# One order of work per stage in a recurrent-attention and expert kernel on one core

## The chip, the core and the metric

The kernel runs on one core of a Trainium2 chip. The time is device microseconds of one execution. The core has four engines for arithmetic, PE (matmul), DVE (vector), ACT (scalar functions) and POOL (general purpose), and a fifth, SP, which here only issues DMAs. Each engine works through its own list of instructions in order; they meet at semaphores. POOL and ACT issue some DMAs too, from their own lists.

## The reference, cut to what matters

```python
xn = layernorm(x)                                   # x: [2, 2048, 128]
n = layernorm(xn, ln1_w, ln1_b)
q = l2norm(silu(n @ Wq)); k = l2norm(silu(n @ Wk)); v = silu(n @ Wv)    # 8 heads of 128
beta, alpha = sigmoid(n @ Wb), sigmoid(n @ Wa)
# delta rule, over t:  S = a_t (S - b_t k_t (k_t S)) + b_t k_t v_t ;  o_t = q_t S
y = xn + o @ Wo
s = y + gelu(layernorm(y, ln2_w, ln2_b) @ W1 + b1) @ W2 + b2
scores = sigmoid(xn @ gate.T)                       # 32 experts in 8 groups
# the best 4 groups by scores + bias, of them the best 6 experts per row
routed = sum over the 6 experts of weight * (silu(xn @ g.T) * (xn @ u.T)) @ d.T
shared = (silu(xn @ sg.T) * (xn @ su.T)) @ sd.T
out = x + s * silu(routed + shared)
```

## The kernel before

The 4096 rows make 32 tiles of 128 rows. Each tile is worked on as two halves of four heads, so there are 64 half-tiles, and the program is a list of slots, one half-tile entering per slot: an even slot takes the first half of a tile, the odd slot after it the second. In slot s PE projects q, k and v of half-tile s (`project_q`, `project_k`, `project_v`, L749, four heads of 128 columns each), ACT applies silu and squares them, DVE sums the squares (`sums`, L1663, once per slot), POOL takes the root (`norms`, L1996 to L2000) and scales k (`scale_k`, kdec, L2006), PE turns q and k (`turn_q`, `turn_k`, L769), ACT copies them (L1226, L1244), and PE makes the two sets of products q·k and k·k for two heads at a time (`products(s, 0)` and `products(s, 1)`, L789 and L790). DVE multiplies the products by the decays (MA, L1688), and with that frees the PSUM banks psA that the next projection writes.

Behind the newest half-tile others are in flight. Three slots later its triangular matrix is inverted, in steps on PE between which DVE or ACT copies: `first_P` (L799), `first_T` (L806), `second_P` (L814), `second_T` (L824), `last_P` (L833), `last_W` (L842); `first_TW`, `second_TW` on DVE write Tm and Wt (L1702 to L1713), `second_Q` and `last_Q` on ACT write Qm (L1248, L1252). Four slots later comes the recurrence: `rec_KS` (L855), `rec_U` (L866), `rec_out` (L876, L877), `rec_dS` (L885) on PE, `rec_S` on DVE (L1735). Six slots later, in even slots for the first tile half and the odd slot after it, the output projection and the feed-forward part of a tile: `fin_x1` (L955), `fin_T` (L961), `fin_w1` (L966), `fin_w2` (L973) on PE, `fin_norm` on DVE (x, L1756), `fin_rsqrt` (L1977, L1979) and `fin_bias` (x1b, L2019) on POOL, gelu on ACT (L1313).

The expert part is laid over this in stages:

- slots 0 to 7, the first slots: the gates, the router and its counts, on all rows;
- slots 7 to 21 (and one last scatter in 22), scatter: POOL writes each row to the places of its six experts, 192 indirect DMAs (L1962) of one tile and one expert choice each; from slot 8 one tile of the shared expert goes through PE in each slot (`shared_T`, `shared_G`, `shared_hT`, `shared_Y`);
- slots 24 to 51, expert: two batches of four 128-row groups per slot through PE (`moe_T`, `moe_G`, `moe_hT`, `moe_Y`);
- slots 54 on, last: POOL gathers six expert rows per row (L1972, six indirect DMAs a tile, two tiles in a slot, into four buffers), DVE weighs and adds them (mixing, L1791);
- from slot 64 on no half-tile enters any more: the drain, in which the rest of the recurrence, the feed-forward part of four tiles and the gathers and mixing of ten go on.

The order on every engine is written by hand as a list of calls in the body of a loop over all slots, one list for even and one for odd slots, each call under a condition that leaves it out where the slot has none of its work. So one order holds in all stages. In scatter slots before, POOL issues up to 13 scatters: `scattered_at(s, 0)` gives nine in slot s, `scattered_at(s - 1, 1)` the other four a slot later. In an even slot the two `causal` masks (L2012, from a loaded decay) stand between the four and the nine, in an odd slot all thirteen stand together, and `scale_k` behind them. In the last stage all twelve gathers of a slot stand together, ahead of `scale_k`.

Of the kernel before, what the change touches and what calls it, by code (L numbers as in the profile page):

```python
# [21 lines left out]
BASE = 16  # L22
# [16 lines left out]
def build(nc, x, wqkv, wba, wo, ln1, ln2, w1, b1, w2, b2, gate_t, ecb, wd, sh_gu, sh_down,  # L39
# [39 lines left out]
    with ExitStack() as ctx:  # L79
# [386 lines left out]
        def _(sp):  # L466
# [60 lines left out]
            def load_rows(q):  # L527
                if q == 0:
                    sp.wait_ge(scattered, 16 * SCATS)
                if q < 2:  # L530
                    sp.wait_ge(shares_ready, TOPK * 3)
                else:
                    sp.wait_ge(xs_turned, nth(q - 2))
                sp.dma_start(xs[:, q % 2], xs_dram[q * MB * P:(q + 1) * MB * P, :].rearrange("(n p) d -> p n d", p=P)).then_inc(xs_in[q % 2], 16)

            def load_experts(q):
                if q == 0:
# [71 lines left out]
            for s in range(NSLOTS):  # L609
                if s % 2 == 0:  # L610
                    for f in finals_at(s - 1 - 2):
# [3 lines left out]
                    if first_batch(s - 1) is not None:  # L615
                        store_batch(first_batch(s - 1))
                    if second_batch(s - 1 + 1) is not None:
                        load_experts(second_batch(s - 1 + 1))
                    if s - 1 == SCAT0:
                        owners()  # L620
                    if s - 1 >= 1 and alive(s - 1 + 1):
                        load_C(s - 1 + 1)
                    if alive(tile(s - 1 - LAGF), TILES) and s - 1 >= LAGF:
                        store_s(tile(s - 1 - LAGF))
                    if alive(tile(s - 2), TILES):
                        blocks_to_partitions(tile(s - 2))
                    for f in finals_at(s - 1 + 1):
                        load_again(f)
                    for f in finals_at(s - 2):
                        store(f)  # L630
                    if shared_at(s - 1) is not None:
                        store_shared(shared_at(s - 1))
                    if second_batch(s - 1 + 1) is not None:
                        load_rows(second_batch(s - 1 + 1))
                    if second_batch(s - 1) is not None:
                        store_batch(second_batch(s - 1))
                    if s >= 1 and alive(s + 1):
                        load_C(s + 1)
# [1475 lines left out]
```

## Time and profile before

| | us |
|---|---|
| median of 3 runs | 1862.39 (1854.6 to 1864.04) |
| the profiled execution | 1853.97 |
| its span | 1852.2 |
| PE busy in it | 1413.2 (76%) |
| DVE | 1100.2 (59%) |
| ACT | 790.9 (43%) |
| POOL | 691.8 (37%) |

The profile is of one execution. Busy time is the sum of an engine's instructions, and for PE it is modelled, so a full PE needn't be one at its peak. A row of a group gives busy time, the mean of one instruction, and the idle time of its engine just before such instructions with what ended most of it; "issue" stands for no wait that the profile shows, and "remote" for a releaser that it can't name. PEclk is the clock that TensorE was granted, as a share of full speed; its levels are 1.2 and 2.4 GHz.

### The profile page before, as it was taken

The numbers are of one execution on the slowest core, as the hardware profiler recorded it, in microseconds if no ns is written. First come the engines' busy times: TensorE is split into PE (matmuls) and PEld (weight loads), VectorE is DVE, ScalarE is ACT, GpSimd is POOL, SyncE is SP. The second block draws the span as 40 slices with busy tenths as digits, with TensorE's granted clock in tenths as the row PEclk, the third lists the DMA queues.
The fourth block names the chain that finished last, engine by engine and source line by source line (L and its number), as shares of the span: only waits on it lengthen the run. The fifth ranks groups of instructions, "written<-read, shape, count | busy, mean of one in ns | idle before, by whom it ended". The sixth has DMA issues, their size and how long they took to land.

```text
span 1852.2 us, 33261 instructions
## 1 busy us (share of the span) xinstructions
PE 1413.2 (76%) x11285; PEld 1198.4 (65%) x11286; DVE 1100.2 (59%) x3134; ACT 790.9 (43%) x1606; POOL 691.8 (37%) x832
## 2 busy tenths in 40 slices
PE   3757667677676768999999999999986757676552
PEld 2536556566565657888888888888865546555442
DVE  3578854465454436666666666666665646565534
ACT  3643332332233234565556666665543324223112
POOL 2411164645565462211222112122134555546543
PEclk9778787778788778999999999999997778778766
DMA  5820122222222222444555554455422222322212
GB/s 155 355 70 20 27 60 53 58 50 55 53 69 53 53 56 59 128 134 127 134 139 137 139 136 129 128 130 144 129 62 65 62 60 63 76 62 59 62 48 64
DMA packets 281945, 169.65 MB, mean 92 GB/s; under 512 B 126321, under 2 KB 256818, under 8 KB 279858
## 3 DMA queue, kind: packets, MB, share of 16 engines
q1 hardware_dynamic: 267474, 127.66, 27.2%
q0 software_dynamic: 12288, 25.19, 4.7%
q10 hardware_dynamic: 2016, 14.68, 1.9%
q8 instruction: 91, 1.49, 0.3%
q14 instruction: 76, 0.62, 0.1%
HBM read 110.54 MB, written 56.89 MB: 90 GB/s over the span
## 4 chain that ended last, share of the span: by engine, by line
PE 32%; DVE 13%; another core or an unknown queue 9%; issue 3%; DMA 2%; SPq 2%; ACT 2%; POOL 1%; POOLq 0%; DVEq 0%; ACTq 0%
PE psA L749 4%; PE psM L903 3%; PE psM L915 2%; DVE blkT L1653 2%; PE psB L799 2%; DVE blkP L1649 2%; DVE region L1791 2%; PE psL L955 2%; PE psB L806 2%; PE psA L789 1%; PE psC L866 1%; PE psA L790 1%; PE psC L855 1%; PE psC L876 1%
## 5 line engine op out<-in xcount | busy, mean ns | idle before, releaser
L749 PE MATMUL psA<-wqkv_sb,nT 128*128 128x512 f32 x384 | 237.6, 730 | 90.6 <-DVE MA L1688 78.9
L1962 POOL DMA_INDIRECT xs_scratch<-xn,row x192 | 190.9, 994 | 58.4 <-issue 55.8
L1972 POOL DMA_INDIRECT region<-ys_scratch,row x192 | 185.2, 964 | 66.7 <-issue 55.1
L2006 POOL TENSOR_TENSOR kdec<-qk,rn 128x512 f32<-128x512 f32 x64 | 67.9, 1061 | 334.9 <-PE psC L885 292.6
L749 PEld LDWEIGHTS psA<-wqkv_sb,nT 128*128 128x128 f32 x384 | 73.9, 223 | 137.3 <-DVE MA L1688 80.9
L1688 DVE TENSOR_TENSOR MA<-psA,decay 128x512 f32<-128x512 f32 x128 | 85.4, 686 | 114.8 <-remote 88.0
L1710 DVE COPY Tm<-psB 32x128 f32<-32x128 f32 x64 | 18.1, 283 | 203.5 <-remote 157.5
L2019 POOL TENSOR_TENSOR x1b<-x,b_sb 128x128 f32<-128x128 f32 x32 | 14.5, 453 | 330.3 <-DVE x L1756 330.3
L789 PE MATMUL psA<-kT 128*128 128x128 f32 x512 | 124.8, 332 | 1.2 <-ACT qT L1244 1.2
L833 PE MATMUL psB<-Tm,MA 64*64 64x64 f32 x512 | 52.0, 255 | 94.7 <-DVE Tm L1710 67.1
L1698 DVE TENSOR_TENSOR Qm<-psB,level 128x512 f32<-128x512 f32 x64 | 44.2, 690 | 129.3 <-PE psB L799 129.0
L790 PE MATMUL psA<-qT,kT 128*128 128x128 f32 x512 | 118.1, 319 | 0.0
L1996 POOL TENSOR_SCALAR rn<-ssq 128x8 f32<-128x8 f32 x64 | 15.4, 241 | 273.3 <-DVE ssq L1663 270.0
L1252 ACT ACTIVATE Qm<-psB 64x256 f32<-64x256 f32 x64 | 24.2, 378 | 207.2 <-remote 171.2
L1653 DVE TENSOR_TENSOR blkT<-blkT,blkP 64x15 f32<-64x15 f32 (+7 forms) x480 | 102.1, 213 | 16.5
L1649 DVE TENSOR_TENSOR blkP<-blkM,blkT 64x15 f32<-64x15 f32 (+7 forms) x480 | 102.2, 213 | 15.3
L833 PEld LDWEIGHTS psB<-Tm,MA 64*64 64x64 f32 x512 | 42.9, 163 | 105.3 <-issue 103.3
L1735 DVE SCALAR_TENSOR_TENSOR S<-S,dec,psC 128x128 f32<-128x128 f32 x256 | 71.7, 342 | 65.8 <-remote 59.1
L1998 POOL TENSOR_TENSOR rn<-rn,nhalf 128x8 f32<-128x8 f32 x64 | 107.3, 1677 | 5.3
L1263 ACT ACTIVATE U<-psC 128x512 f32<-128x512 f32 x64 | 38.2, 597 | 159.4 <-PE psC L866 154.1
L799 PEld LDWEIGHTS psB<-base,MA 128*128 128x128 f32 x512 | 74.9, 214 | 41.1 <-issue 28.8
L876 PE MATMUL psC<-qgT,S 128*128 128x128 f32 x512 | 99.6, 276 | 2.3 <-issue 1.3
(226 smaller groups left out, 3818.5 us busy)
## 6 DMA issues: line engine op xcount, KB each, us to landing
region<-in_wd SPq DMA_DIRECT2D x224, 128.0 KB, 2.4
decay<-C_scratch SPq DMA_DIRECT2D x64, 256.0 KB
Eb<-E_scratch SPq DMA_DIRECT2D x64, 256.0 KB
xs_scratch<-S ACTq DMA_DIRECT2D x14, 1024.0 KB, 12.5
region<-xs_scratch SPq DMA_DIRECT2D x56, 256.0 KB, 3.6
ys_scratch<-region SPq DMA_DIRECT2D x56, 256.0 KB, 3.4
blocks_scratch<-MA SPq DMA_DIRECT2D x256, 8.0 KB, 1.6
inverted_scratch<-blkT SPq DMA_DIRECT2D x64, 64.0 KB
```

The costliest lines, as they stand in the source:

```text
L749: return nc.tensor.matmul(psA[bank][:], nT[:, tile(s) % 4, :], wqkv_sb[:, what, half * W4:(half + 1) * W4], start=True, stop=True)
L789: nc.tensor.matmul(psA[part][:, j * 2 * P:j * 2 * P + P], kT[:, r, c], kT[:, r, c], start=True, stop=True)
L790: last = nc.tensor.matmul(psA[part][:, j * 2 * P + P:(j + 1) * 2 * P], kT[:, r, c], qT[:, c], start=True, stop=True)
L799: last = nc.tensor.matmul(psB[0][:, h * P:(h + 1) * P], MA[:, s % 4, h, 0, :], base[:, 0, s % 2, h, :], start=True, stop=True)
L833: last = nc.tensor.matmul(psB[0][HP:P, h * HP:(h + 1) * HP], MA[0:HP, s % 4, h, 0, HP:P], Tm[0:HP, h * P:h * P + HP], start=True, stop=True)
L876: nc.tensor.matmul(psC[0][:, c], S[:, tile(s) % B, hh, :], qgT[:, r, c], start=True, stop=False)
L1649: step(nc.vector.tensor_tensor(blkP[:, 0:rest, 0:left], blkM[:, j, left:BASE].unsqueeze(2).to_broadcast([NQ, rest, left]), blkT[:, 0, j, 0 ...
L1653: step(nc.vector.tensor_tensor(blkT[:, 0, left:BASE, 0:left], blkT[:, 0, left:BASE, 0:left], blkP[:, 0:rest, 0:left], ALU.subtract), 2 * j ...
L1688: nc.vector.tensor_tensor(MA[:, r, 2 * part:2 * part + 2, :, :], psA[part][:].rearrange("p (h a i) -> p h a i", h=2, a=2), d.unsqueeze(2). ...
L1962: nc.gpsimd.indirect_dma_start(xs_dram, bass.IndirectOffsetOnAxis(row[:, t, k:k + 1], 0), xn[:, t, :], None).then_inc(scattered, 16)
L1972: nc.gpsimd.indirect_dma_start(gath[:, t % 4, k, :], None, ys_dram, bass.IndirectOffsetOnAxis(row[:, t, k:k + 1], 0)).then_inc(gathered[t ...
L1998: nc.gpsimd.tensor_tensor(rn[:, 0, :], rn[:, 1, :], nhalf[:], ALU.pow).then_inc(norms_ready, 1)
```

## The change

The loop over all slots is cut into five on every engine: slots 0 to 8 (`ROUTED`), 8 to 24 (`MOE0`), 24 to 52 (`MOE0 + MOEN`), 52 to 64 (`GROUPS`), and the drain as a plain list of calls. Each of them has an even and an odd order of its own, with calls at the seams where an order carries work into the next slot. The tables of calls are long (1,800 lines of diff), so only what isn't order is shown, with a line or two of the loops:

```diff
-    PER = max(1, -(-SCATS // 15))
+    PER = max(1, -(-SCATS // 16))
     SCATN = -(-SCATS // PER)
     FIRSTS = -(-2 * PER // 3)
+    ROUTED = SCAT0 + 1
...
             def load_rows(q):
-                if q == 0:
-                    sp.wait_ge(scattered, 16 * SCATS)
                 if q < 2:
+                    sp.wait_ge(scattered, 16 * SCATS)
                     sp.wait_ge(shares_ready, TOPK * 3)
...
             def first_P(s):
+                if s == 0:
+                    pe.wait_ge(xnT_ready, 2 * CHUNKS)
...
             def rec_KS(s):
+                if s == 0:
+                    pe.wait_ge(nTc_ready, 2 * CHUNKS)
...
             def gate_exps(c):
+                use_exp_and_ln()
...
             def decay_exps(c):
+                use_exp_and_ln()
...
             def exp_D(t, half):
-                if half == 0:
-                    use_exp_and_ln()
-                    if t % CHUNK == 0:
-                        act.wait_ge(bias_ready, nth(t // CHUNK))
+                use_exp_and_ln()
+                if half == 0 and t % CHUNK == 0:
+                    act.wait_ge(bias_ready, nth(t // CHUNK))
...
+                dve.wait_ge(OT_done, nth(s))
...
             begin()
-            for s in range(NSLOTS):
+            for s in range(0, ROUTED):
```

PER is 12 in place of 13 and FIRSTS 8 in place of 9, so 16 slots of 12 scatters stand where 14 had 13 and one 10; as POOL issues them, slot 7 has a run of 12, slot 8 one of 8, slots 9 to 22 have 12 each and slot 23 the last four. `load_experts` gets the second batch's wait as `load_rows` does; the line on OT_done is in `rec_S`. The router's middle part on DVE is cut into `groups_masked`, `experts_marked` and `experts_weighed`, called at their own places. `use_exp_and_ln` makes ACT load the table of exp and ln where another is in, so there are more loads.

On POOL in the scatter stage, an even slot and the odd one after it (rn is norms, frstd fin_rsqrt, decay causal, xs_scratch a scatter). Before:

```order
L1979 TENSOR_TENSOR frstd<-frstd,nhalf 128x1
L1962 DMA xs_scratch<-xn,row 28672x128 x4
L2012 AFFINE_SELECT decay<-decay 128x512 x2
L1962 DMA xs_scratch<-xn,row 28672x128 x9
L2006 TENSOR_TENSOR kdec<-qk,rn 128x512
L1996 TENSOR_SCALAR rn<-ssq 128x8
L1998 TENSOR_TENSOR rn<-rn,nhalf 128x8
L2000 TENSOR_TENSOR rn<-rn,dec 128x4
L1962 DMA xs_scratch<-xn,row 28672x128 x13
```

After:

```order
L2599 TENSOR_TENSOR frstd<-frstd,nhalf 128x1
L2632 AFFINE_SELECT decay<-decay 128x512 x2
L2582 DMA xs_scratch<-xn,row 28672x128 x12
L2626 TENSOR_TENSOR kdec<-qk,rn 128x512
L2616 TENSOR_SCALAR rn<-ssq 128x8
L2618 TENSOR_TENSOR rn<-rn,nhalf 128x8
L2620 TENSOR_TENSOR rn<-rn,dec 128x4
L2639 TENSOR_TENSOR x1b<-x1,b2_sb 128x128
L2582 DMA xs_scratch<-xn,row 28672x128 x12
```

Both causal masks now stand ahead of the even slot's scatters, which are one run of twelve, and the odd slot's run of twelve follows x1b, which stood ahead of the next even slot's norms.

On POOL in the last stage, the end of the last odd slot and the drain (region<-ys_scratch is a gather). Before:

```order
L2000 TENSOR_TENSOR rn<-rn,dec 128x4
L1972 DMA region<-ys_scratch,row 128x128 x12
L2006 TENSOR_TENSOR kdec<-qk,rn 128x512
L2019 TENSOR_TENSOR x1b<-x1,b2_sb 128x128
L1977 TENSOR_SCALAR frstd<-fmv 128x1
L1979 TENSOR_TENSOR frstd<-frstd,nhalf 128x1
L1972 DMA region<-ys_scratch,row 128x128 x24
```

After:

```order
L2620 TENSOR_TENSOR rn<-rn,dec 128x4
L2592 DMA region<-ys_scratch,row 128x128 x6
L2626 TENSOR_TENSOR kdec<-qk,rn 128x512
L2592 DMA region<-ys_scratch,row 128x128 x6
L2639 TENSOR_TENSOR x1b<-x1,b2_sb 128x128
L2597 TENSOR_SCALAR frstd<-fmv 128x1
L2599 TENSOR_TENSOR frstd<-frstd,nhalf 128x1
L2592 DMA region<-ys_scratch,row 128x128 x30
```

In every odd slot of the last stage six gathers stand ahead of kdec, and six more behind it; in the drain the runs are 30, 18 and 12 where they were 24, 24 and 12.

On PE in an odd slot of the last stage (psB with 32x32 is second_P and second_T, with 64x64 last_P and last_W; kT and qT products; kdec rec_dS). Before:

```order
L769 MATMUL psA1<-ident,hat 128x128 x4
L814 MATMUL psB0<-Tm,MA 32x32 x8
L769 MATMUL psA0<-ident,hat 128x128 x4
L824 MATMUL psB1<-Qm,Wt 32x32 x8
L885 MATMUL psC1<-U,kdec 128x128 x4
L833 MATMUL psB0<-Tm,MA 64x64 x4
L789 MATMUL psA0<-kT 128x128
L790 MATMUL psA0<-qT,kT 128x128
...
L789 MATMUL psA1<-kT 128x128
L790 MATMUL psA1<-qT,kT 128x128
```

After:

```order
L891 MATMUL psA1<-ident,hat 128x128 x4
L1011 MATMUL psC1<-U,kdec 128x128 x4
L891 MATMUL psA0<-ident,hat 128x128 x4
L938 MATMUL psB0<-Tm,MA 32x32 x8
L911 MATMUL psA0<-kT 128x128
L912 MATMUL psA0<-qT,kT 128x128
...
L948 MATMUL psB1<-Qm,Wt 32x32 x8
L911 MATMUL psA1<-kT 128x128
L912 MATMUL psA1<-qT,kT 128x128
...
L957 MATMUL psB0<-Tm,MA 64x64 x4
```

The products now stand ahead of second_T and of last_P, and rec_dS ahead of both.

## Rows read from the trace of the kernel before

**Rows 1.** The page's head.

```profile
span 1852.2 us, 33261 instructions
```

**Rows 2.** Windows: length, busy us (instructions) of PE, PEld, DVE, ACT, POOL, PEclk, DMA.

```profile
0.00:199.00 199.00, 112.57 (x714) 90.06 (x714) 131.58 (x397) 81.47 (x165) 45.51 (x59) 0.83 0.43 143
...
253.00:704.60 451.60, 315.74 (x2278) 261.40 (x2278) 221.42 (x586) 152.02 (x308) 242.87 (x274) 0.80 0.22 56
...
747.40:1354.30 606.90, 600.96 (x5440) 524.72 (x5439) 407.47 (x1134) 370.18 (x755) 124.98 (x184) 1.00 0.50 132
1354.30:1692.00 337.70, 230.47 (x1691) 189.13 (x1689) 201.73 (x583) 117.90 (x235) 172.56 (x196) 0.80 0.27 64
1692.00:1852.20 160.20, 72.29 (x557) 65.85 (x555) 72.77 (x232) 27.83 (x61) 76.17 (x84) 0.71 0.23 59
```

**Rows 3.** Line L1663, two windows: ns min/median/max, first and last start in us.

```profile
L1663 DVE TENSOR_REDUCE ssq<-hat x15: 1207/1219/1223, 252.7 to 704.6; 128x8 f32<-128x1024 f32 x15
...
L1663 DVE TENSOR_REDUCE ssq<-hat x3: 1208/1211/1220, 704.6 to 747.4; 128x8 f32<-128x1024 f32 x3
```

**Rows 4.** The page's groups: busy us, mean ns | idle before, releaser.

```profile
L1962 POOL DMA_INDIRECT xs_scratch<-xn,row x192 | 190.9, 994 | 58.4 <-issue 55.8
L1972 POOL DMA_INDIRECT region<-ys_scratch,row x192 | 185.2, 964 | 66.7 <-issue 55.1
```

**Rows 5.** Timeline, 288 to 310 us: start us, us, instruction [idle before <-releaser].

```profile
288.24 1.09 POOL L1962 DMA_INDIRECT xs_scratch<-xn,row  x1 [0.29 <-POOL rn L2000]
...
293.21 0.66 PE L769 MATMUL psA<-ident,hat 128*128 128x128 f32 x4
...
299.83 0.28 ACT L1248 ACTIVATE Qm<-psB 128x128 f32<-128x128 f32 x1 [9.78 <-remote]
...
300.16 0.64 PE L824 MATMUL psB<-Qm,Wt 32*32 32x32 f32 x16 [6.29 <-ACT Qm L1248]
...
303.62 0.95 POOL L1962 DMA_INDIRECT xs_scratch<-xn,row  x1 [0.30 <-issue]
...
306.98 0.28 DVE L1710 COPY Tm<-psB 32x128 f32<-32x128 f32 x1 [14.60 <-remote]
```

**Rows 6.** Timeline, 1634 to 1654 us, an odd slot of the last stage.

```profile
1634.61 1.23 POOL L1972 DMA_INDIRECT region<-ys_scratch,row  x1 [0.28 <-POOL rn L2000]
...
1638.98 0.58 ACT L1244 COPY qT<-psA 128x512 f32<-128x512 f32 x1 [0.71 <-remote]
...
1648.83 0.94 POOL L1972 DMA_INDIRECT region<-ys_scratch,row  x1 [0.30 <-issue]
...
1650.51 1.04 POOL L2006 TENSOR_TENSOR kdec<-qk,rn 128x512 f32<-128x512 f32 x1 [0.75 <-remote]
1651.97 0.38 ACT L1252 ACTIVATE Qm<-psB 64x256 f32<-64x256 f32 x1 [12.41 <-remote]
1652.16 1.29 DVE L1688 TENSOR_TENSOR MA<-psA,decay 128x512 f32<-128x512 f32 x2 [0.58 <-remote]
```

**Rows 7.** Timeline of DVE, an even slot and the odd one after it.

```profile
1595.61 1.21 DVE L1663 TENSOR_REDUCE ssq<-hat 128x8 f32<-128x1024 f32 x1
...
1630.05 1.21 DVE L1663 TENSOR_REDUCE ssq<-hat 128x8 f32<-128x1024 f32 x1
...
1659.64 1.21 DVE L1663 TENSOR_REDUCE ssq<-hat 128x8 f32<-128x1024 f32 x1
```

**Rows 8.** Timeline of ACT, 304 to 335 us: a table load.

```profile
330.66 0.46 ACT L1305 ACTIVATE hT<-psL,ln_sb 128x128 f32<-128x128 f32 x1 [0.31 <-PE psL L961]
331.13 1.28 ACT L1128 ACT_TABLE_LOAD   x1
```

**Rows 9.** Timeline of POOL in the drain.

```profile
1720.04 0.45 POOL L2019 TENSOR_TENSOR x1b<-x,b_sb 128x128 f32<-128x128 f32 x1 [9.19 <-DVE x L1756]
...
1775.78 0.45 POOL L2019 TENSOR_TENSOR x1b<-x,b_sb 128x128 f32<-128x128 f32 x1 [15.75 <-DVE x L1756]
```

**Rows 10.** Groups of DVE, 44 to 112 us: busy us, mean ns | idle before.

```profile
L1663 DVE TENSOR_REDUCE ssq<-hat 128x8 f32<-128x1024 f32 x4 | 4.9, 1220 | 13.3 <-ACT hat L1214 13.3
```

More of the change, by code:

```diff
@@ L623, in _ @@
[L623 to L632, printed above, removed]
@@ L1038, in _ @@
[L1038 to L1047 removed]
+                    products(s, 1)
                     if alive(s - LAGB):
@@ new lines, in _ @@
+            first_P(ROUTED - 1 - LAGB)
+            fin_w1(tile(ROUTED - 2 - LAGF))
+            rec_U(ROUTED - 1 - LAGC)
+            project_v(ROUTED - 1)
+            ranks(1)
+            rec_out(ROUTED - 1 - LAGC)
+            first_T(ROUTED - 1 - LAGB)
+            fin_w2(tile(ROUTED - 1 - LAGF - 1))
+            second_P(ROUTED - 1 - LAGB)
+            rec_dS(ROUTED - 1 - LAGC)
+            turn_k(ROUTED - 1)
+            turn_q(ROUTED - 1)
+            second_T(ROUTED - 1 - LAGB)
+            products(ROUTED - 1, 0)
@@ new lines, in _ @@
+            last_W(GROUPS - 1 - LAGB)
+            fin_x1(tile(GROUPS - LAGF))
+            first_P(GROUPS - LAGB)
+            first_T(GROUPS - LAGB)
+            rec_KS(GROUPS - LAGC)
+            rec_U(GROUPS - LAGC)
+            second_P(GROUPS - LAGB)
+            rec_out(GROUPS - LAGC)
+            rec_dS(GROUPS - LAGC)
+            fin_T(tile(GROUPS - LAGF))
+            second_T(GROUPS - LAGB)
+            fin_w1(tile(GROUPS - LAGF))
+            rec_KS(GROUPS + 1 - LAGC)
+            last_P(GROUPS - LAGB)
@@ new lines, in _ @@
+            last_W(GROUPS - LAGB)
+            fin_w2(tile(GROUPS + 1 - LAGF - 1))
+            first_P(GROUPS + 1 - LAGB)
+            rec_U(GROUPS + 1 - LAGC)
+            first_T(GROUPS + 1 - LAGB)
+            rec_dS(GROUPS + 1 - LAGC)
+            second_P(GROUPS + 1 - LAGB)
+            rec_out(GROUPS + 1 - LAGC)
+            second_T(GROUPS + 1 - LAGB)
+            last_P(GROUPS + 1 - LAGB)
+            fin_x1(tile(GROUPS + 2 - LAGF))
+            last_W(GROUPS + 1 - LAGB)
+            rec_KS(GROUPS + 2 - LAGC)
@@ new lines, in _ @@
+            first_P(GROUPS + 2 - LAGB)
+            first_T(GROUPS + 2 - LAGB)
+            rec_U(GROUPS + 2 - LAGC)
+            rec_dS(GROUPS + 2 - LAGC)
+            second_P(GROUPS + 2 - LAGB)
+            fin_T(tile(GROUPS + 2 - LAGF))
+            rec_out(GROUPS + 2 - LAGC)
+            fin_w1(tile(GROUPS + 2 - LAGF))
+            rec_KS(GROUPS + 3 - LAGC)
+            second_T(GROUPS + 2 - LAGB)
+            last_P(GROUPS + 2 - LAGB)
+            last_W(GROUPS + 2 - LAGB)
+            rec_U(GROUPS + 3 - LAGC)
@@ L1125, in _ @@
+            fin_w2(tile(GROUPS + 3 - LAGF - 1))
+            rec_out(GROUPS + 3 - LAGC)
+            fin_x1(tile(GROUPS + 4 - LAGF))
+            rec_dS(GROUPS + 3 - LAGC)
+            fin_T(tile(GROUPS + 4 - LAGF))
+            fin_w1(tile(GROUPS + 4 - LAGF))
+            fin_w2(tile(GROUPS + 5 - LAGF - 1))
         @block.scalar
```

1544 lines of the change are left out of this document (1088 added, 456 removed).

## The prediction

> **What bounds the kernel now.** I read the page's head for the span [rows 1], then the windows, one per stage [rows 2]: the program is 64 half-tile slots in five stages, and each stage has its own limit. In the expert stage (747 to 1354 us) PE is busy 600.96 of 606.9 us at clock 1.00. There PE is the bound and an order can win at most the 5.9 us that are left. In the scatter stage (253 to 705) no engine is full: PE 315.74 and POOL 242.87 of 451.6 us, and the granted clock falls to 0.80. The last stage (1354 to 1692) looks the same: PE 230.47, POOL 172.56 of 337.7, clock 0.80. In the first stage DVE is the fullest, 131.58 of 199; in the drain nothing reaches half.
>
> So the waits of the scatter and the last stage must be explained. The starts of the row sums of squares (L1663, once per slot) give the beat: 14 slots from 252.7 to 704.6, which is 64.6 us a pair of slots, and 42.8 us for the pair that follows and has one scatter left [rows 3]. An expert pair takes 606.9/14 = 43.3 [rows 2] with far more matmul work in it. What the slow pairs have more is a run of indirect DMAs on POOL, one per 1.26 to 1.29 us (964 or 994 ns busy and 0.3 idle) [rows 4].
>
> [Rows 5] show what such a run does. It starts at 288.24. PE's second transpose group (L769) begins at 293.21 and should need 0.66 us, but the ACT copy that waits for an earlier PE result starts at 299.83, PE's next group (L824, behind that copy) at 300.16, and DVE's Tm only at 306.98, after 14.60 us idle with an unnamed ("remote") releaser. The last scatter started at 303.62. So **PE's ends are reported late while POOL issues indirect DMAs**, the last about 2.4 us after the last issue. A gather run does the same [rows 6]: it starts at 1634.61, the twelfth gather starts at 1648.83 and ends near 1649.8, and ACT's Qm starts at 1651.97, after 12.41 us idle, DVE's MA at 1652.16. kdec on POOL ends the run at 1650.51.
>
> At this point the Trainium skill ("SBUF — State Buffer", section "Who interferes with whom") speaks against me: it says that DMA never contends with a compute engine and that PE and ACT never wait on anyone. By that rule the late ends would have some other cause, and splitting a run would be worth nothing; the rows above, with the idle in DVE and ACT on both sides of a run's end, speak for the run. The rule's outcome is rival two below.
>
> **The change, part by part.** *Last stage (12 slots).* Before, odd slots issue 12 gathers, then kdec. Now it is six, kdec, six, and PE has products(s, 0) ahead of second_T and products(s, 1) ahead of last_P, where both stood behind last_P. An odd slot was 29.6 us (1630.05 to 1659.64 [rows 7]): 4.6 to the first gather, 17.5 until MA (1652.16) [rows 6], 7.5 to the next sums. Six gathers take 6 x 1.25 = 7.5 us; with the 2.3 us by which ends came behind the run's end, PE's ends are free 9.8 us after its start instead of 17.4, and the products need only the turned q and k (ACT's copy at 1638.98 [rows 6]). That is up to 7.6 us a pair. The even slot (34.4 us, 1595.61 to 1630.05 [rows 7]) keeps 12 gathers in one run; its products move ahead of fin_w1 and rec_dS, worth 1 us. Six pairs: at most 6 x 8.6 = -52. Two things eat into it: kdec needs PE's rec_dS, so POOL itself waits for a held end in the middle (the 0.75 us remote wait before kdec at 1650.51 is its kind, 2.3 us when late), and DVE's mixing stands in the same gap. I take 6 us a pair, **-36** (0 to -52).
>
> *Scatter stage.* The run of 13 becomes 12, over one slot more. Odd slots lose one issue, 1.26 us. Even slots had 4, causal, 9 and now have both causal halves first and then 12 in one run: one issue fewer (-1.26) but three more behind one release. 14 slots x 1.26 = -18. Slot 22, which was nearly free of scatters, now has twelve: half of the difference between a loaded and an unloaded pair, (64.6 - 42.8)/2 = +11. In even slots project_q moves ahead of shared_Y and last_W, but project_k, which feeds the squares that feed the next run, gets rec_KS ahead of it too: one group of eight matmuls and a wait for DVE's S. I charge 1.25 us a pair, +10. One more table load per pair, 1.28 us [rows 8], half of it on the path: +5. Sum **+8**. Below: the new order takes the gelu load out of the path behind the run, -2 loads more per pair, about -25 in all. Above: if the lost break counts fully, the ends wait for three more issues, 3 x 1.26 = 3.8 us, in each of 16 slots, +60.
>
> *Table loads.* exp_D asks for its table in each half, and so do the gates: by the orders of both kernels 55 loads more, 55 x 1.28 = 70 us of ACT [rows 8]. Two per pair in the expert stage are 28, 36 us on an ACT that is busy 370.18 of 606.9 [rows 2]: ACT goes to 406, hidden while PE is full. If one in four were on PE's path it would cost 9. The load at 331.13 starts 0.01 us behind the end of the instruction before it (330.66 + 0.46) [rows 8].
>
> The Trainium skill ("ScalarE: Activation LUTs", section "What ACT_TABLE_LOAD costs") adds a drain of about 1380 ns to each load, 2.66 us together: an estimate by that page is 146 us of ACT, not 70. The rows show no gap ahead of the load, and the sum goes by them.
>
> *Expert stage.* PE's order is new, but PE can only win back idle: 5.9 us. I take **-4** (-6 to +9).
>
> *First stage.* DVE waits 13.3 us for the squares in 44 to 112 [rows 10], and later only computes. A first order of its own, with the router cut into three, can fill part: **-6** (0 to -13). The new waits (first_P(0) for all normalised chunks, rec_KS(0) for their other copy) hold PE's queue, all recurrence work behind them; both come three or four slots after the chunks are made, so nothing is charged. rec_S on DVE now waits for PE's rec_out too; in PE's new order rec_out stands ahead of rec_dS, which rec_S waits for anyway, except in the first stage's even slots and two places of the drain, where DVE and the mixing behind it wait for eight matmuls more: 2 us each at most, inside the bounds of both. load_rows and load_experts wait for the scatters for both first batches on SP: the last four scatters are in slot 23, a slot ahead of the first expert slot; nothing is charged, 5 us if that cover goes.
>
> *Drain.* Its steps are the FFN of one tile each; x1b of two of them starts at 1720.04 and 1775.78 [rows 9], 55.7 us apart, of which 24 gathers are 30. The same 60 gathers now stand as 30, 18, 12 where they stood 24, 24, 12: the first step 7.5 us longer, the second 7.5 shorter. The order of FFN and recurrence around them is new: **-4** (+15 to -15).
>
> The sum: -36 + 8 - 4 - 6 - 4 = -42, against the profiled execution's 1853.97: 1812. The median of the runs (1862.39) lies 8.4 above the profiled execution, with one of three runs beside it (1854.6); I add half, 4, and forecast **1816**, 2.5% below the median.
>
> **Rivals.** *One: the scatter stage gains too.* If the gelu and exp loads leave the path behind the run, that stage is -25 in place of +8: 1816 - 33 = 1783. For it: ACT's waits behind a run are long, so what follows them is all latency. Against: half of the table work is added, not moved. 0.18.
>
> *Two: the last stage gains nothing*, because the hold doesn't end at the break, or has another cause (the skill's rule would say so). The break then only costs POOL kdec's wait in the middle of the run, 1 us a pair, +6: -6 + 8 - 4 + 6 - 4 = 0, 1854 + 4 = 1858. For it: POOL's kdec waits for PE, so the break may itself be held. 0.14.
>
> *Three, slower: the lost break in even scatter slots.* PE's ends, which the causal half let through after four scatters, are held through 12, and project_k queues behind them: +60 there; the last stage, whose even slots have the same run, gives half, -18. -6 + 60 - 4 - 18 - 4 = +28: 1886. It decides when the eight pairs of slots 8 to 23 come out over (494.7 + 50)/8 = 68 us each (now 451.9 + 42.8 = 494.7 [rows 3]). 0.21.
>
> **How the numbers follow.** The forecast has 0.47. Faster by over 0.5% (about what a measurement here can tell): forecast and rival one, 0.65; within 0.5%: rival two, 0.14; slower: rival three, 0.21. The range goes from 1768 (below rival one, with the drain's lower bound) to 1874 (half of the way into rival three), which leaves about 0.06 below and 0.13 above.
>
> **What would show it.** Odd last slots of 22 to 24 us with MA starting 10 us after the first gather, even ones near 33; the scatter pairs near 63 to 65; expert pairs 43.0; 55 more loads on ACT without a wait of PE for them in the expert stage. It's wrong if DVE's MA in odd last slots still starts only after the second six gathers, or if scatter pairs pass 68.

## The result and the profile after

The changed kernel takes 1870.98 us (median of 10 runs, 1867.69 to 1881.97), the kernel before 1853.82 (10 runs): the ratio is 1.0094, 95% interval 1.0071 to 1.0117. It is slower, where 1816 us was forecast, 2.5% below the median of 1862.39 known then and 2.0% below this one. The profiled execution took 1875.89 us, its span is 22 us longer than before [rows 1]:

```profile
span 1874.1 us, 33399 instructions
```

The windows by stage, cut at the slot starts of the changed kernel (columns as in [rows 2]), and the beat of the sums of squares in the scatter stage (as in [rows 3]):

```profile
260.10:720.80 460.70, 318.93 (x2273) 266.71 (x2272) 215.99 (x582) 158.95 (x314) 231.12 (x256) 0.78 0.19 51
...
778.20:1374.80 596.60, 595.04 (x5452) 523.83 (x5451) 402.27 (x1137) 407.99 (x784) 138.10 (x184) 1.00 0.51 134
```

```profile
L2077 DVE TENSOR_REDUCE ssq<-hat x15: 1207/1211/1220, 260.1 to 720.8; 128x8 f32<-128x1024 f32 x15
...
L2077 DVE TENSOR_REDUCE ssq<-hat x3: 1207/1220/1220, 720.8 to 778.2; 128x8 f32<-128x1024 f32 x3
```

Cut at the starts of these sums, the 22 us fall into five pieces (us, profiled executions):

| slots | before | after | difference | forecast |
|---|---|---|---|---|
| 0 to 7, first | 208.0 | 215.4 | +7.4 | -6 |
| 8 to 23, scatter | 494.7 | 518.1 | +23.4 | +8 |
| 24 to 51, expert | 606.9 | 596.6 | -10.3 | -4 |
| 52 to 62, last | 335.9 | 340.1 | +4.3 | -36 |
| 63 and the drain | 162.0 | 159.1 | -2.9 | -4 |
| sum | | | +21.9 | -42 |

Of the 64 us between forecast and result, 40 lie in the last stage, 15 in the scatter stage and 13 in the first. In the last stage the odd slots did get shorter, from 29.5 to about 26 us, but even ones from slot 54 on went from 31 to 35 us to 36 to 37. In an even slot before, PE turned q and k, and ACT had copied both, ahead of the run of gathers, so the first half of the products and its MA came out within the run (columns as in [rows 5]):

```profile
1603.00 0.60 PE L769 MATMUL psA<-ident,hat 128*128 128x128 f32 x4
...
1603.69 0.59 ACT L1244 COPY qT<-psA 128x512 f32<-128x512 f32 x1
...
1604.38 1.11 POOL L1972 DMA_INDIRECT region<-ys_scratch,row  x1 [0.17 <-issue]
...
1611.05 0.69 DVE L1688 TENSOR_TENSOR MA<-psA,decay 128x512 f32<-128x512 f32 x1
```

An even and an odd slot of the changed kernel:

```profile
1558.53 1.09 POOL L2592 DMA_INDIRECT region<-ys_scratch,row  x1 [0.18 <-issue]
...
1563.78 1.97 PE L891 MATMUL psA<-ident,hat 128*128 128x128 f32 x8
...
1572.18 0.58 ACT L1517 COPY kT<-psA 128x512 f32<-128x512 f32 x1 [8.76 <-issue]
...
1572.42 0.95 POOL L2592 DMA_INDIRECT region<-ys_scratch,row  x1 [0.30 <-issue]
...
1575.76 0.58 ACT L1534 COPY qT<-psA 128x512 f32<-128x512 f32 x1 [3.00 <-remote]
...
1578.67 0.69 DVE L2102 TENSOR_TENSOR MA<-psA,decay 128x512 f32<-128x512 f32 x1 [12.68 <-PE psA L912]
```

```profile
1593.04 1.23 POOL L2592 DMA_INDIRECT region<-ys_scratch,row  x1 [0.28 <-POOL rn L2620]
...
1600.55 1.05 POOL L2626 TENSOR_TENSOR kdec<-qk,rn 128x512 f32<-128x512 f32 x1
...
1602.59 0.69 DVE L2102 TENSOR_TENSOR MA<-psA,decay 128x512 f32<-128x512 f32 x1 [5.61 <-remote]
...
1608.33 0.69 DVE L2102 TENSOR_TENSOR MA<-psA,decay 128x512 f32<-128x512 f32 x1 [2.30 <-remote]
```

In the odd slot the break works as forecast for the first half of the products: MA starts 9.55 us after the first gather, where it started 17.5 us after it [rows 6]. The second half of the products is made behind the break, while the second run goes on; its MA comes 5.7 us later. In the even slot PE now turns q and k 5.3 us into the run of twelve (1563.78 against 1558.53). The copy of k starts only at 1572.18 and that of q at 1575.76, 2.4 us after the last gather has ended, so all the products, both MA and the projection come behind the run.

In the scatter stage the same thing shows in slot 14, an even one. Before, second_T, the first products and fin_w1 came in and right behind the break that the causal masks made:

```profile
459.01 1.25 POOL L2012 TENSOR_SCALAR_AFFINE_SELECT decay<-decay 128x512 f32<-128x512 f32 x2
...
459.80 0.44 PE L824 MATMUL psB<-Qm,Wt 32*32 32x32 f32 x16
460.17 0.49 PE L789 MATMUL psA<-kT 128*128 128x128 f32 x2
...
463.13 1.16 PE L966 MATMUL psL<-hT,w_sb 128*128 128x128 f32 x8
...
471.87 3.78 PE L749 MATMUL psA<-wqkv_sb,nT 128*128 128x512 f32 x4 [5.80 <-DVE MA L1688]
```

After, twelve scatters run from 463.33 on and nothing breaks them. Tm comes 2.2 us after the last one has ended, and MA, the squares and the next sums follow one by one:

```profile
463.33 1.09 POOL L2582 DMA_INDIRECT xs_scratch<-xn,row  x1 [0.17 <-issue]
...
477.43 0.96 POOL L2582 DMA_INDIRECT xs_scratch<-xn,row  x1 [0.30 <-issue]
...
480.59 0.28 DVE L2124 COPY Tm<-psB 32x128 f32<-32x128 f32 x1 [11.65 <-remote]
...
484.84 1.34 DVE L2102 TENSOR_TENSOR MA<-psA,decay 128x512 f32<-128x512 f32 x2
...
490.49 1.22 DVE L2077 TENSOR_REDUCE ssq<-hat 128x8 f32<-128x1024 f32 x1 [0.66 <-ACT hat L1505]
```

The expert stage, on the other hand, won more than PE's idle time. PE's busy time itself (which is modelled, as said above) went down, from 600.96 [rows 2] to 595.04 us, at clock 1.00 in both. The groups of PE in that stage, before and after (line, engine, operation, names, shapes, count | busy us, mean ns | idle before):

```profile
L749 PE MATMUL psA<-wqkv_sb,nT 128*128 128x512 f32 x168 | 86.5, 610 | 0.3 <-DVE MA L1688 0.2
...
L769 PE MATMUL psA<-ident,hat 128*128 128x128 f32 x224 | 34.4, 276 | 0.2 <-DVE hat L1668 0.2
```

```profile
L871 PE MATMUL psA<-wqkv_sb,nT 128*128 128x512 f32 x168 | 85.0, 601 | 0.0
...
L891 PE MATMUL psA<-ident,hat 128*128 128x128 f32 x224 | 31.3, 273 | 0.0
```

The same 224 transposes take 3.1 us less. Before, they stood in 56 groups of four with other work between them; in the new order 28 of these groups stand in pairs, as 14 groups of eight. That this is why they take less fits the rows, but no run changed it alone.

### The profile page after: what moved, and what is told of

The parts are those of the page before. It is cut to its first block and busy times, and to the rows that moved or that the text cites. A ratio compares the mean times of both kernels' runs of the same rounds, so it can differ in the third digit from the quotient of the medians.

```text
span 1874.1 us, 33399 instructions
## 1 busy us (share of the span) xinstructions
PE 1422.2 (76%) x11284; PEld 1211.7 (65%) x11286; DVE 1089.1 (58%) x3134; ACT 860.2 (46%) x1661; POOL 708.7 (38%) x832
## 5 line engine op out<-in xcount | busy, mean ns | idle before, releaser
L871 PE MATMUL psA<-wqkv_sb,nT 128*128 128x512 f32 x384 | 220.5, 675 | 36.7 <-DVE MA L2102 30.9
L911 PE MATMUL psA<-kT 128*128 128x128 f32 x512 | 129.5, 343 | 64.4 <-ACT qT L1534 55.6
L911 PEld LDWEIGHTS psA<-kT 128*128 128x128 f32 x512 | 99.6, 242 | 73.0 <-issue 57.5
L2077 DVE TENSOR_REDUCE ssq<-hat 128x8 f32<-128x1024 f32 x64 | 77.7, 1215 | 83.0 <-ACT hat L1505 83.0
L871 PEld LDWEIGHTS psA<-wqkv_sb,nT 128*128 128x128 f32 x384 | 67.7, 209 | 68.3 <-issue 47.7
L2067 DVE TENSOR_TENSOR blkT<-blkT,blkP 64x15 f32<-64x15 f32 (+7 forms) x480 | 98.7, 206 | 17.5 <-DVE blkP L2063 1.0
L2063 DVE TENSOR_TENSOR blkP<-blkM,blkT 64x15 f32<-64x15 f32 (+7 forms) x480 | 98.0, 204 | 14.9
L1003 PE MATMUL psC<-MA,U 128*128 128x128 f32 x512 | 100.6, 279 | 0.0
L912 PEld LDWEIGHTS psA<-qT,kT 128*128 128x128 f32 x512 | 99.8, 242 | 0.0
L1002 PEld LDWEIGHTS psC<-qgT,S 128*128 128x128 f32 x512 | 79.2, 195 | 30.8 <-ACT U L1553 30.5
L948 PE MATMUL psB<-Qm,Wt 32*32 32x32 f32 x1024 | 31.8, 203 | 82.6 <-ACT Qm L1538 43.7
## 6 DMA issues: line engine op xcount, KB each, us to landing
xs_scratch<-S ACTq DMA_DIRECT2D x14, 1024.0 KB, 11.5
```

Source lines behind the costliest of these rows:

```text
L871: return nc.tensor.matmul(psA[bank][:], nT[:, tile(s) % 4, :], wqkv_sb[:, what, half * W4:(half + 1) * W4], start=True, stop=True)
L911: nc.tensor.matmul(psA[part][:, j * 2 * P:j * 2 * P + P], kT[:, r, c], kT[:, r, c], start=True, stop=True)
L912: last = nc.tensor.matmul(psA[part][:, j * 2 * P + P:(j + 1) * 2 * P], kT[:, r, c], qT[:, c], start=True, stop=True)
L1002: nc.tensor.matmul(psC[0][:, c], S[:, tile(s) % B, hh, :], qgT[:, r, c], start=True, stop=False)
L1003: last = nc.tensor.matmul(psC[0][:, c], U[:, c], MA[:, r, h, 1, :], start=False, stop=True)
L2063: step(nc.vector.tensor_tensor(blkP[:, 0:rest, 0:left], blkM[:, j, left:BASE].unsqueeze(2).to_broadcast([NQ, rest, left]), blkT[:, 0, j, 0 ...
```

## The experiments

The runs came from several chips: the first four below from one, those on both breaks together and on the first stage from a second, all others from a third. Every ratio is against runs of the kernel before on the chip of that run, but the changed kernel's own 1.0094 comes from its own set of runs. So where a run is set against the changed kernel, times from its own chip stand beside it. The chips differ: with the changed order, untouched, the last stage takes 335.6 to 340.8 us in three runs and 317.9 to 327.5 in four on the third chip.

**Do the stages stand apart?** The first run takes the calls of slots 0 to 23 in the order of before (with 13 scatters) and the rest in the changed order, on every engine:

```diff
-    PER = max(1, -(-SCATS // 16))
+    PER = max(1, -(-SCATS // 15))
...
+            order.play([('b', 24), ('a', None)], SRC)
```

The last line stands on every engine; `b` is the list of calls of the kernel before, up to slot 24, and `a` that of the changed one. exp_D asks for its table as each of them did.

> Slots 0 to 23 in the order (and with the 13 scatters and the table loads) of the kernel before, from slot 24 on the order of the changed kernel. Theory A (the loss lies in the stages, and each stage keeps its own time): slot 24 begins at 747 us as before, the expert stage takes 596 to 597 as in the changed kernel, the last stage and the drain 0 to 2 more than before: about 1852 - 10 = 1842 us of span, 1.5% under the changed kernel. Rival B (the stages are coupled, what one order loses another has prepared): the expert stage does not keep its 10 us, or the last one loses: 1852 or more.

Measured: 1843.62 us, ratio 0.9958 (0.9932 to 0.9984). Slot 24 begins at 749.8, the expert stage takes 598.4, the last 335.6, the drain 160.1. So each stage keeps its own time in this mixture, and the gain of the changed order that is left here is that of the expert stage.

**Is it the run of indirect DMAs that holds PE's ends?** A pause, a memset on POOL, behind every third scatter and gather, in the kernel before:

```diff
+            def pause():
+                if pauses[0]:
+                    pool.wait_ge(paused, pauses[0])
+                nc.gpsimd.memset(pause_sb[:], 0.0).then_inc(paused, 1)
+                pauses[0] += 1
...
+                if i % 3 == 2:
+                    pause()
```

with pause_sb of 128x512, and once more of 128x1:

> The kernel before with one more POOL instruction, a memset of 128x512, behind every third scatter and every third gather. Theory A (PE's ends are held while POOL issues indirect DMAs without a break of some 7 us, and a short piece of other POOL work lets them through): runs of 3 stay under that, the pairs of scatter and last slots fall from 64 to about 52 to 56, the whole by 80 to 150 us, to 1700 to 1770. Rival B (the ends are late as long as the descriptors of a slot are being worked off, however they are spaced, or for a reason that has nothing to do with POOL): the pauses only lengthen POOL's path by 4 x 0.5 us a slot, 28 slots: +40 to +60, 1890 to 1910.

> The same with a memset of 128x1 as the pause, so POOL stops for some 0.1 to 0.3 us only. Theory A in the form that any other instruction between two indirect DMAs lets PE's ends through: the same gain as with the long pause or some us more. In the form that POOL has to be off the DMAs for some time: little or nothing gained, 1840 to 1860. Rival B: 1855 to 1880.

Measured: 1745.63 us with the long pause, ratio 0.9425 (0.9377 to 0.9474), and 1847.66 with the short one in one run, beside 1850.43. With the long one scatter took 436.6 us in place of 494.7 and the last stage 302.8 in place of 335.9; with the short one 493.1 and 333.6. The group of Tm on DVE (the columns of [rows 4]) in the kernel before and with the long pause, and POOL with it:

```profile
L1710 DVE COPY Tm<-psB 32x128 f32<-32x128 f32 x64 | 18.1, 283 | 203.5 <-remote 157.5
```

```profile
L1712 DVE COPY Tm<-psB 32x128 f32<-32x128 f32 x64 | 18.1, 283 | 150.4 <-remote 94.4
```

```profile
451.00 0.55 POOL L1964 MEMSET pause_sb<- 128x512 f32 x1
...
455.21 0.54 POOL L1964 MEMSET pause_sb<- 128x512 f32 x1
```

and with the short one:

```profile
L1712 DVE COPY Tm<-psB 32x128 f32<-32x128 f32 x64 | 18.2, 284 | 228.1 <-remote 167.9
```

```profile
459.81 0.12 POOL L1964 MEMSET pause_sb<- 128x1 f32 x1
...
463.61 0.11 POOL L1964 MEMSET pause_sb<- 128x1 f32 x1
```

Three scatters and the long pause take 4.21 us (451.00 to 455.21), three and the short one 3.80: the short memset fits into the gap of 0.3 us that lies between two issues anyway. More work on POOL made the kernel 6% faster, so a run without a stop does hold up what waits for PE. A stop of 0.54 us lets the ends through and one of 0.12 us doesn't, so it isn't another instruction as such; no length between them was run. What exactly is held up, and where, and whether it is the issuing or the DMAs behind it that holds it, no run here tells. The Trainium skill ("SBUF — State Buffer", "Who interferes with whom") says that DMA never contends with a compute engine, in a section on the ports of SBUF. Whether a port is what is held, these rows don't show; but what the prediction drew from that rule, that splitting a run would be worth nothing, is refuted by 105 us.

The changed kernel with the same long pause:

> The changed kernel with the same long pause behind every third scatter and gather. Theory A: its scatter pairs fall from 66 to about 54, its last pairs from 63 to about 52, the whole from 1871 to 1720 to 1780. Rival B: 1910 to 1930.

Measured: 1766.11 us in one run. Scatter takes 471.5 us, 35 more than the order of before with the same pauses on the same chip, 11 of them in slots 22 and 23, which now have runs; last stage 300.9, drain 147.4, 2 and 5 less. So the orders of the last stage are worth about the same once the hold is broken. The 35 us are less certain than they look: a run further down plays the scatter stage in the order of before with the same pauses on another chip, the same instructions in the same order on PE, DVE, ACT and POOL, and there it takes 401.2 us in place of 436.6.

**The added table loads.** Without the requests that the change added:

```diff
             def exp_D(t, half):
-                use_exp_and_ln()
+                if half == 0:
+                    use_exp_and_ln()
```

(and none in gate_exps and decay_exps).

> The changed kernel without the 55 requests for the exp table that it added (both halves of a tile's decay, the gates): 146 loads are left of 165, since in the new order silu or gelu stands between the two halves in most pairs. Theory A (the loss of 21 us comes from where the new order puts PE's transposes and products against POOL's runs; the loads are mostly hidden): 19 loads of 1.28 us are 24 us of ACT, and at most 0 to 6 us of them show: 1865 to 1871; the last stage, where the second load stood ahead of the copy of k, by up to 1.3 us a pair. Rival B (the added loads are the loss): 12 to 24 us less, 1847 to 1859.

Measured: 1.0042 (1.0020 to 1.0063), 1847.63 us. Against the changed kernel's 1.0094 that would be 0.5%, 9 us, between the two expectations. But on the same chip the runs below with all the loads and another edit that won little take 1849.53 and 1853.59 us, and the stages say the same: scatter takes 513.2 us, where the run with split gathers, whose scatter stage is that of the changed kernel, takes 516.0, and the last stage 321.8, within the 317.9 to 327.5 of that chip. So 2 to 6 us came back, as the first expectation has it, and the loads are not the loss. A load of the changed kernel's last stage, with the instructions of ACT on both sides:

```profile
1556.59 1.28 ACT L1526 ACTIVATE decay<-decay,la 128x128 f32<-128x128 f32 x4 [0.76 <-POOL decay L2632]
1557.88 1.28 ACT L1417 ACT_TABLE_LOAD   x1
1559.18 1.28 ACT L1526 ACTIVATE decay<-decay,la 128x128 f32<-128x128 f32 x4
```

`use_exp_and_ln` loads the table also where it is already in: at 1557.88 the exps of one half stand ahead of it and those of the other half behind it. The 19 loads that this run saves are of that kind. The Trainium skill ("ScalarE: Activation LUTs", "What ACT_TABLE_LOAD costs") has 2.66 us for a switch to another table, of which about 1.38 are a drain. No drain shows here, nor at the switch in [rows 8]: each load begins 0.01 us behind the instruction before it, and the one here has the next exp behind it 0.02 us after its end.

**The sixteenth slot.** 13 scatters in 15 slots again, in the changed order:

```diff
-    PER = max(1, -(-SCATS // 16))
+    PER = max(1, -(-SCATS // 15))
```

> The changed kernel with 13 scatters a slot again (15 slots), all orders as changed. Theory A (a slot with a run costs what the run's length and the hold behind it make it): the pair of slots 22 and 23, now nearly free of scatters, falls from 57.4 to about 44 to 46, and the seven pairs before it grow by the two more issues each, 2.5 us, from 460.7 to about 475: sum 0 to +5, 1871 to 1876. Rival B (the sixteenth slot is the loss, one issue more a slot costs little): -10 to -14, 1857 to 1861.

Measured: 1.0068 (1.0046 to 1.0090); seven pairs 479.4 and the last one 40.3, together 519.8 against 518.1 (in the profile of the changed kernel, 460.7 and 57.4; on this chip, in the run with split gathers, 458.9 and 57.1, together 516.0). Theory A's stage time came out: one issue less a slot and the sixteenth slot cancel, and how the 192 scatters are dealt out over the slots hardly matters.

**The run in even last slots.** kdec of the even slot between its two groups of six gathers:

```diff
                 else:
+                    scale_k(s - 1)
                     for t in finals_at(s - 1 + 1)[0:1]:
                         gather(t)
                     fin_bias(tile(s - 1 - LAGF))
-                    scale_k(s - 1)
```

> The changed kernel with kdec of an even last slot between its two groups of six gathers, where the changed order has twelve in one run ahead of it. Theory A (in even slots the new order has PE turn q and k some microseconds into the run, so the copies of q and k are held to the run's end and all products come behind it): the copies come about 10 us after the run's start in place of 17, the even slots fall from 36.6 to about 32 to 33, the last stage by 15 to 25 us. Rival B (even slots wait for PE's own chain, or POOL's kdec, which waits for rec_dS, moves the second six so that they hold the projection instead): even slots 36 to 40, the whole within 5 us of 1871 or above.

Measured: 0.9975 (0.9948 to 1.0002), 1.2% under the changed kernel's 1.0094; 1831.47 us, where the runs with another edit on the same chip (table loads, sixteenth slot, PE's and ACT's order) take 1847.63 to 1853.76. Even slots take 28.3 to 28.6 us from slot 56 on (32.9 to 37.0 in the four runs on this chip that leave that stage as it was), the last stage 298.5 in place of their 317.9 to 327.5. The timeline of an even slot:

```profile
1593.33 1.09 POOL L2592 DMA_INDIRECT region<-ys_scratch,row  x1 [0.17 <-issue]
...
1599.74 0.95 POOL L2592 DMA_INDIRECT region<-ys_scratch,row  x1 [0.30 <-issue]
...
1601.86 0.58 ACT L1517 COPY kT<-psA 128x512 f32<-128x512 f32 x1 [3.74 <-remote]
...
1607.96 1.10 POOL L2626 TENSOR_TENSOR kdec<-qk,rn 128x512 f32<-128x512 f32 x1 [7.27 <-PE psC L1011]
```

The copy of k starts 8.5 us after the first gather, where it was 13.7. kdec now waits 7.27 us for rec_dS between the two groups of gathers; the slots got shorter all the same.

**PE's and ACT's order in even scatter slots.** Both products ahead of fin_T and fin_w1 on PE, and then also ACT's copies ahead of the exps:

```diff
                     rec_dS(s - LAGC)
+                    products(s, 0)
+                    products(s, 1)
                     fin_T(tile(s - LAGF))
                     shared_Y(shared_at(s))
                     fin_w1(tile(s - LAGF))
-                    products(s, 0)
                 else:
-                    products(s - 1, 1)
```

```diff
+                    copy_qT(s)
+                    copy_kT(s)
+                    second_Q(s - LAGB)
                     exp_D(tile(s), 0)
-                    second_Q(s - LAGB)
                     exp_D(tile(s), 1)
-                    copy_qT(s)
-                    copy_kT(s)
```

> The changed kernel with both products of an even scatter slot ahead of fin_T, shared_Y and fin_w1 on PE, where the changed order has them behind fin_w1 (the second one in the next slot). Theory A (in even slots the products wait for fin_w1, whose input is a copy on ACT that is held to the run's end, though their own inputs lie ready some us earlier): MA starts right at the release and the projection 3 to 5 us earlier; even slots fall from about 33.3 to 29 to 31, the stage by 15 to 30 us. Rival B (the copies of q and k, which stand behind two table loads on ACT, or second_T are what is late, and PE's order behind them makes no difference): within 5 us of the changed kernel.

> The same, and on ACT the copies of q and k and second_Q ahead of both halves of the decay's exp (with their two table loads), as they stood in the kernel before. Theory A: most is won by PE's order alone, this adds 0 to 8 us. Rival B: this is what wins, 15 us or more against the run with PE's order alone.

Measured: 1.0066 (1.0038 to 1.0094), scatter 514.2 us; and 1.0107 (1.0069 to 1.0146), 520.6 us, beside 516.0 for the stage as changed on this chip. In the first run the little that rival B expected came out, but its cause, the copies, falls with the second, and theory A falls with the first: neither order is the loss. That what is held waits for the run's end in whatever order it stands would explain both; it isn't shown by itself.

**The lost break in even scatter slots.** The masks between four and eight scatters:

```diff
                     fin_rsqrt(tile(s - LAGF))
-                    causal(s)
-                    causal(s + 1)
                     if s >= ROUTED + 1:
                         for i in scattered_at(s - 1, 1):
                             scatter(i)
+                    causal(s)
+                    causal(s + 1)
```

> The changed kernel with the two causal masks between the four and the eight scatters of an even slot again. By the third rival of the prediction (the lost break costs 3.8 us in even slots): even slots fall by 3 to 4 us, the stage by 20 to 30. If what counts is what PE has ready when POOL breaks (in the changed order the first products stand far behind): 0 to 8 us.

Measured: 0.9973 (0.9934 to 1.0013), again 1.2% under the changed kernel; 1830.11 us beside the 1849.53 and 1853.76 of the pair above on the same chip. Slots 8 to 23 take 499.3 us in place of 518.1 (516.0 in the run with split gathers); most even slots 31.4 to 31.7 in place of 33 to 35, the odd ones much as they were. Tm now comes out 8.4 us after the first scatter, behind the break, where it came after 17.3 (timeline, an even slot):

```profile
454.75 1.09 POOL L2582 DMA_INDIRECT xs_scratch<-xn,row  x1 [0.18 <-issue]
...
459.67 1.24 POOL L2632 TENSOR_SCALAR_AFFINE_SELECT decay<-decay 128x512 f32<-128x512 f32 x2
...
463.19 0.28 DVE L2124 COPY Tm<-psB 32x128 f32<-32x128 f32 x1 [0.43 <-PE psB L948]
...
472.99 1.29 DVE L2102 TENSOR_TENSOR MA<-psA,decay 128x512 f32<-128x512 f32 x2 [5.54 <-remote]
```

**Both breaks together** (the two edits above in one kernel):

> The changed kernel with the masks between four and eight scatters in even scatter slots and kdec between the even last slots' gathers. If the two lost breaks add up (each alone took the changed kernel from 1.009 of before to 0.997): 0.983 to 0.988 of before, 1809 to 1818 on a chip where before takes 1840. If they overlap (PE's or DVE's chain becomes the limit): 0.990 to 0.997.

Measured: 1832.37 us beside 1851.19, ratio 0.9883 (0.9836 to 0.9930): 2.1% under the changed kernel, and 2.0% under the run that follows, on the same chip and with these two stages as changed (1869.54). It lies between the two expectations, and its interval covers both. So two places on POOL decide whether the new orders gain or lose. The stages do not add up as simply as the ratio: scatter takes 493.5 us, 25 under that run's, but the last stage 328.6, only 12 under its 340.8. The even slots there win 32 us together and the odd ones lose 20, where they hardly lost any with the split gathers alone; the profiled execution is the slowest of the six, and why the odd slots lose stays open.

**The first stage.** The order of before in slots 0 to 7 only:

```diff
+            order.play([('b', 8), ('a', None)], SRC)
```

> Slots 0 to 7 in the order of before (the second part of the scatters of slot 7 still goes to slot 8), all later ones as changed, 12 scatters a slot. If the new order of the first stage cost its 7 us: slot 8 begins 5 to 8 us earlier than in the changed kernel (252 to 255) and the rest is as there: 1.005 to 1.007 of before. If slot 7's run of scatters cost them: slot 7 is 24 to 27 us as it was, slot 8 begins at 256 to 260 or the four scatters held over make slot 8 longer by as much: 1.008 to 1.010.

Measured: 210.4 us for slots 0 to 7 in place of 215.4, but 1.0102 (1.0042 to 1.0163) for the whole. By the traces 4 to 5 of the 7 us are the order's (214.6 in the run with both breaks, on this chip); slots 4 and 6 take 28.9 and 29.2 us in place of 35.9 and 35.1, and slot 5 29.1 in place of 19.6. The ratio is too wide to confirm it, and why that order is slower was not tried.

**What the runs point to.** The order of before up to slot 23, the changed one from 24 on, and the long pause behind every third scatter and gather; then, with the even gathers split as above, behind every second:

```diff
-                if i % 3 == 2:
+                if i % 2 == 1:
                     pause()
...
-                    if (t * TOPK + k) % 3 == 2:
+                    if (t * TOPK + k) % 2 == 1:
                         pause()
```

> Slots 0 to 23 in the order of before, from 24 on in that of the changed kernel, with the long pause behind every third scatter and gather. If stages and pauses add up: first stage and scatter as with pauses in the kernel before (683.5 at slot 24), expert 597, last and drain as with pauses in the changed kernel (44.6 + 224.9 + 178.9): 1729 us. If the orders do not add up: 1740 to 1750.

> Slots 0 to 23 in the order of before, from 24 on as changed but with kdec between the even last slots' gathers, and the long pause behind every second scatter and gather. With runs of two (2.5 us) no end is held: slots of scatter and last stages as even as those of the expert stage, 24 to 27 us each, 1650 to 1700 by the profile of the run with pauses behind every third. If a pause costs more than it gives back when it comes more often (each 0.5 us of POOL, six a slot): 1700 or more.

Measured: 1692.37 us, ratio 0.9200 (0.9169 to 0.9231), and 1649.77, ratio 0.8973 (0.8924 to 0.9021). The first is 37 us below what was expected; in its profile slot 24 already begins 38 us early, at 645.0 in place of 683.5, with the same instructions in the same order. So that gain is the chip's or the run's and not the mixture's, and whether orders and pauses add up isn't shown. The second lies at the lower edge of what was expected. There scatter takes 397.2 us (401.2 in the first), the last stage 282.2 (289.9), the drain 132.2 (145.7), so the shorter runs did little for the scatter stage, and what they did in the last one can't be told from the split gathers. Slots are not as even as expected: from slot 56 on some 30 us for even and 21 for odd ones. Its page, with the group of MA in the kernel before ahead of it, and its windows of scatter and last stage (slots 8 to 21 and 54 to 61):

```profile
L1688 DVE TENSOR_TENSOR MA<-psA,decay 128x512 f32<-128x512 f32 x128 | 85.4, 686 | 114.8 <-remote 88.0
```

```profile
span 1653.0 us, 33564 instructions
...
L2590 DVE TENSOR_TENSOR MA<-psA,decay 128x512 f32<-128x512 f32 x128 | 85.3, 684 | 52.0 <-PE psA L1047 41.4
```

```profile
242.90:595.10 352.20, 291.75 (x2277) 244.20 (x2277) 222.79 (x586) 151.13 (x308) 302.59 (x366) 0.90 0.29 71
...
1282.80:1490.60 207.80, 157.55 (x1213) 127.64 (x1212) 159.15 (x432) 92.51 (x175) 162.22 (x199) 0.85 0.33 82
```

DVE sits idle for 52.0 us ahead of MA where it was 114.8, and most of that has PE's products as its releaser, by name. The granted clock in the scatter stage is 0.90 where it was 0.80 [rows 2]; how much of the gain is the clock's was not taken apart.

## Why the prediction was wrong

**What bounds the kernel** was read rightly outside the expert stage: the hold of PE's ends behind a run of indirect DMAs is real and worth more than 100 us, and two lost breaks in such runs decide whether the change gains. It failed in pricing the change by it. 1871 us lie within the range that was given, which reached half of the way into rival three, but on the other side of the kernel before.

**Last stage, -36 forecast, +4 measured.** The step that failed is that the even slot, which keeps twelve gathers in one run, would gain 1 us from its products' new place. PE's transposes moved behind second_T, the projection of v and last_P, so that they fall 5.3 us into the run, where they had ended ahead of it, and the copies of k and q are held; the six even slots together went from 186.7 to 210.6 us, 4 us lost in each. The odd slots' term was mis-sized too: the five of them won 19.7 us, 4 each, where 6 a pair were taken, and they ended at about 26 us and not at 22 to 24, because only one half of the products comes out in the break. With the even slot's break put back the stage is 298.5 us, 19 to 29 under the untouched stage on that chip.

**Scatter, +8 forecast, +23 measured.** The step that failed is "one issue fewer but three more behind one release", which went into the sum with the issue alone, so that the lost break stood in it at nothing; it was kept as the upper bound and as rival three. Put back, it gave 17 to 19 us, some 2 to 3 us in each of the eight even slots. The terms for the length of the runs fared better: 13 scatters a slot in the changed order cost 19 to 21 us in the seven pairs, where -18 was forecast for 12, and slot 22 cost 17, where +11 was. Together that is -2 to -4 and not -7. What is left is about 25 us for the order, where 15 were charged, for project_k's place and a table load; what these two cost was not measured by itself.

**Expert, -4 forecast, -10.3 measured.** The bound "PE can only win back idle" was wrong: of the 10.3 us, 4.4 are idle, as forecast, and 5.9 are busy time.

**First stage, -6 forecast, +7.4 measured.** DVE's wait of 13.3 us [rows 10] was taken for time that an order could win. It is still 11.5 us in the same window of the changed kernel. Slots 2, 4 and 6 grew by 6 to 7 us each, and slots 1, 3 and 5 lost 1.7, 3.8 and 9.5. 4 to 5 of the 7 us are the order's by the traces; the rest, and the cause, are open. **Drain**, -4 against -2.9: the size is right, but nothing was worked out for it, so that is luck.

**Table loads**: half of one load a pair in the scatter stage's sum, a bound in the expert stage and none elsewhere. 19 loads less gave back 2 to 6 us on that chip, so nothing here says that they were mis-sized by much.

Of the rivals, the third names the mechanism that happened and its place, the lost break in even scatter slots. Its price was wrong: 3.8 us in each of 16 slots, +60, though only eight of these slots are even, which makes 30; 17 to 19 were measured. By its own sign, pairs of over 68 us, it did not happen: they take 518.1/8 = 64.8. That its 1886 lies near 1871 is luck, since its last stage still gained 18 us and the measured one lost 4. It stood at 0.21.

## What to carry to other kernels

A break in a run of DMAs that POOL issues can be worth more than the work that it delays: before such a run is made longer or whole, see which results of PE come out in the gap, and who waits for them. Where a mechanism has been found in the trace, price every place that the change touches by it, those that only lose a break too, before the gains of the places that it was made for. And a full PE's busy time, as the profile gives it, is not a floor: the same matmuls took 600.96 us in one order and 595.04 in another, at the same clock.

## What was not expected of the hardware

A POOL memset of 0.54 us behind every third indirect DMA took 5.8% off the kernel before, and one of 0.12 us nothing (1847.66 us beside 1850.43, one run). The last of the held ends of PE come 2.2 to 2.4 us after the last indirect DMA of a run has ended on POOL. Ends of ACT came through in the same run: in slot 14 of the changed kernel, 8.7 us into the run, ACT's Qm starts at 471.98 and PE's second_T, which waits for it, at 472.31. What is held, and why, stays open. In the kernel before with a pause behind every third DMA the scatter slots 8 to 21 still take from 20.2 to 32.9 us, so the hold isn't gone there. And the same order differs between chips or runs by more than most edits here: by 13 to 23 us in the last stage, and by 35 us in the scatter stage with pauses.
